# Delta solve in halves with paired key features, late weight loads moved into the attention, and a reordered channel mix

**Profiler page.** How to read it: one execution, slowest core, us unless ns; L and a number is a source line. 1 busy time by engine, 2 the same in 40 slices (tenths; PEclk the granted TensorE clock), 3 DMA queues, 4 the chain that set the end, 5 groups by cost and what they waited for, 6 DMA issues and landing times. The chain is left out here.

```text
span 4118.0 us, 153476 instructions
## 1 busy us (share of the span) xinstructions
PE 3572.1 (87%) x53687; PEld 2518.6 (61%) x53687; DVE 3116.7 (76%) x11539; ACT 2360.2 (57%) x6928; POOL 1731.4 (42%) x2544
## 2 busy tenths in 40 slices
PE   5779999999999977889888898988888887588886
PEld 5646666666666655666666666666666666434444
DVE  5746555555555565999999999999999999567776
ACT  3546666666666655666666666666666664233332
POOL 3437666666676653122222222222222222444444
PEclk9979999999999999999999999999999998899999
DMA  4000000000000003122212222221222122200001
GB/s 108 0 0 1 1 0 0 0 0 0 0 0 0 1 20 70 34 44 44 45 37 44 44 40 43 44 44 36 47 43 45 35 47 41 55 1 0 0 0 42
DMA packets 354298, 108.85 MB, mean 26 GB/s; under 512 B 291641, under 2 KB 344401, under 8 KB 353745
## 3 DMA queue, kind: packets, MB, share of 16 engines
q1 hardware_dynamic: 351456, 100.17, 11.6%
q10 hardware_dynamic: 2288, 1.18, 0.1%
HBM read 54.09 MB, written 47.19 MB: 25 GB/s over the span
## 5 line engine op out<-in xcount | busy, mean ns | idle before, releaser
L723 POOL TENSOR_SCALAR soft_probs<-soft_probs,soft_inv 128x128 f32<-128x128 f32 (+1 forms) x1024 | 763.2, 763 | 384.4 <-DVE soft_inv L765 384.4
L1385 ACT COPY delta_featT<-delta_ps_f 128x512 f32<-128x512 f32 x1024 | 580.4, 617 | 404.6 <-PE delta_ps_f L1500 404.3
L821 ACT ACTIVATE soft_probs<-soft_probs,soft_neg_max 128x128 f32<-128x128 f32 (+1 forms) x1024 | 452.4, 444 | 341.4 <-DVE soft_neg_max L781 341.4
L759 DVE COPY soft_probsT<-soft_ps_t 128x768 f32<-128x768 f32 x256 | 245.1, 957 | 477.6 <-PE soft_ps_t L899 477.6
L1500 PE MATMUL delta_ps_f<-const_ident,delta_feat_k 128*128 128x128 f32 x2048 | 423.6, 289 | 126.4 <-issue 64.8
L1224 DVE SCALAR_TENSOR_TENSOR delta_feat_q<-delta_y_q 128x256 f32<-128x256 f32 x1024 | 500.5, 489 | 23.4 <-ACT delta_y_k L1411 21.4
L1231 DVE TENSOR_TENSOR delta_feat_k<-delta_y_k 128x256 f32<-128x256 f32 x1024 | 431.7, 422 | 0.0
L1500 PE MATMUL delta_ps_f<-const_ident,delta_feat_q 128*128 128x128 f32 x2048 | 393.4, 274 | 0.1
L1485 PE MATMUL delta_ps_j<-w_delta_qkvb,delta_hT 128*128 128x512 f32 x768 | 385.4, 610 | 0.5 <-ACT delta_hT L1402 0.5
L1323 DVE TENSOR_TENSOR delta_products<-delta_solved,delta_coeff 128x31 f32<-128x31 f32 (+15 forms) x992 | 376.5, 380 | 5.9
L1514 PE MATMUL delta_ps_g<-delta_featT 128*32 128x65 f32 x16384 | 351.1, 224 | 27.7 <-issue 20.7
(11 more groups left out here) (283 smaller groups left out, 7936.8 us busy)
## 6 DMA issues: line engine op xcount, KB each, us to landing
delta_lanes<-scratch_gram SPq DMA_DIRECT2D x64, 272.0 KB, 3.8
scratch_solved<-delta_solved SPq DMA_DIRECT2D x64, 256.0 KB, 3.3
delta_inverse<-scratch_solved SPq DMA_DIRECT2D x256, 64.0 KB, 2.3
scratch_gram<-delta_gram SPq DMA_DIRECT2D x128, 68.0 KB
scratch_gram<-delta_gram SPq DMA_DIRECT2D x256, 34.0 KB, 2.2
scratch_before<-residual SPq DMA_DIRECT2D x32, 128.0 KB, 1.8
scratch_after<-residual SPq DMA_DIRECT2D x256, 16.0 KB, 1.5
residual<-scratch_after SPq DMA_DIRECT2D x32, 128.0 KB, 2.1
```

Source lines behind the costliest of these rows:

```text
L723: pool.tensor_scalar(probs[w][:, i, cols], probs[w][:, i, cols], inv[w][:, i, j:j + 1], None, ALU.mult).then_inc(probs_ready, 1)
L821: mm = act.activation(probs[w][:, i, cols], probs[w][:, i, cols], ACT.Exp, scale=-1.0, bias=neg_max[w][:, i, j:j + 1], accum_out=sums[w][: ...
L1385: act.copy(featT[i][:, :, :].rearrange("p n (c s) -> p c n s", c=2)[:, :, :, 0:L], ps_f[i][:, :].rearrange("p (c n s) -> p c n s", c=2, s= ...
```

**Starting point.**

| | before |
|---|---|
| time, median of 3 (lowest, highest) | 4116.86 us (4116.69, 4120.9) |
| profiled execution, its own time | 4119.84 us |
| its span | 4118.0 us, granted clock 0.976 |
| busy share of the span PE / DVE / ACT / POOL | 87% / 76% / 57% / 42% |
| 1500 to 1550 us (second mix), busy of 50 us: PE / DVE / ACT / POOL | 34.21 / 36.70 / 28.95 / 29.10 |
| 1900 to 3300 us (delta attention), busy of 1400 us: PE / DVE / ACT / POOL | 1242.93 / 1324.20 / 907.56 / 364.69 |
| VectorE's wait for `lanes` in 1900 to 3300 us | 35.0 us in 24 waits |
| TensorE's waits for the query features there (PE ps_f <- DVE feat_q) | 44.3 us in 56 waits |

**Computes.**

```
# channel mix, on xn = layernorm(x)
xr = mu_r * xn + (1 - mu_r) * xn_prev
xk = mu_k * xn + (1 - mu_k) * xn_prev
x  = x + sigmoid(xr @ W_r.T) * (relu(xk @ W_k.T)**2 @ W_v.T)

# delta attention: the axis of 32 is the sequence, 256 sequences, 16 heads of 64
hk = [relu(hk), relu(-hk)]; hk = [hk*roll(hk,1), hk*roll(hk,2)]; hk /= hk.sum()   # hq alike
key_denom[s] = sum_d (cumsum(hk)[s-1] * hk[s]); key_denom[0] = 1
hb = sigmoid(hb) * key_denom; hk = hk / (key_denom + EPS)
for t in range(32):
    new_v = b[t] * (v[t] - k[t] @ W); W += outer(k[t], new_v); out[t] = q[t] @ W
out = SCALE * out / (sum_d cumsum_k * q + EPS)
```

**Change tried.** Four things. (1) The late weight loads leave the first stage's SyncE program; in the attention SyncE issues two of them behind each load of an item of x, and SyncE no longer waits there for the first loads of x. (2) In the channel mix VectorE does `ln_apply` of item s-1 as the last thing of step s instead of the first; ScalarE and TensorE go through their items from the oldest to the youngest. (3) The solve works on the lower triangle by halves: the three 128x1024 operations ahead of the chain of columns become pieces of 256 and 512 elements, the coefficients become one of 512 and one of 256, and three small operations become two; 14 preparing operations become 16. (4) The key features of the two heads of a slot are one operation; the solve's operations stand in a slot in up to three groups, ahead of the key features and ahead of each head's query features, and in slot 6, which starts an item's solve, behind all features.

```diff
             with nc.allow_non_contiguous_dma(reason="bias columns, a few hundred words each"):
                 for dst, src in early[0::2]:
                     sp.dma_start(dst, src).then_inc(loaded, 16)
-                for done in heads_in:
-                    sp.wait_ge(done, 16)
                 for u in range(2):
                     cols = slice(TB * (sum(HEAD) + u), TB * (sum(HEAD) + u + 1))
                     sp.dma_start(residual[:, cols, :], x_tiles[:, cols, :]).then_inc(x_in[u], 16)
-                for dst, src in late:
-                    sp.dma_start(dst, src).then_inc(late_in, 16)
 
         @block.scalar
         def _(act):
@@ -275,7 +270,7 @@
             dve.tensor_tensor(weight["sign"][:, :], weight["sign"][:, :], ps_fold[:, P:2 * P], ALU.subtract)
 
 
-def decayed_attention(nc, x, residual, const, weight, heads_in, x_in):
+def decayed_attention(nc, x, residual, const, weight, heads_in, x_in, late, late_in):
 
 
     LAG = 4
...
@@ -303,12 +298,14 @@
         @block.sync
         def _(sp):
 
-            item = lambda b: x[bass.ds(b, 1)].rearrange("b (j p) d -> p (b j) d", p=P)
             head = sum(HEAD)
-            with sp.Fori(0, (B - head) // 2 - 1) as i:
-                for u in range(2):
-                    sp.wait_ge(x_in[u], 16 * (i + 1))
-                    sp.dma_start(tiles(residual, 2 * i + (head + 2 + u)), item(2 * i + (head + 2 + u))).then_inc(x_in[u], 16)
+            share = -(-len(late) // (B - head - 2))
+            with nc.allow_non_contiguous_dma(reason="bias columns, a few hundred words each"):
+                for n, b in enumerate(range(head + 2, B)):
+                    sp.wait_ge(x_in[b % 2], 16 * (n // 2 + 1))
+                    sp.dma_start(tiles(residual, b), x[b:b + 1].rearrange("b (j p) d -> p (b j) d", p=P)).then_inc(x_in[b % 2], 16)
+                    for dst, src in late[share * n:share * (n + 1)]:
+                        sp.dma_start(dst, src).then_inc(late_in, 16)
 
         @block.gpsimd
         def _(pool):
...
@@ -467,6 +464,8 @@
 
             def step(s, u, live):
                 if live(0):
+                    if begun(s - 1):
+                        pool.wait_ge(rstd_done, count(s - 1, 2))
...
@@ -480,12 +479,9 @@
             dve.wait_ge(zeroed, 4)
 
             def step(s, u, live):
-                if live(1):
-                    dve.wait_ge(rstd_done, count(s - 1, 2))
-                    if begun(s - 3):
-                        dve.wait_ge(xt_turned, count(s - 3))
-                    ln_apply(dve, xn[1 - u], tiles(residual, s - 1), mv[1 - u], rstd[1 - u], xn_ready)
                 if live(0):
+                    if begun(s - 1):
+                        dve.wait_ge(ln_done, count(s - 1, 4))
                     ln_stats(dve, tiles(residual, s), stats, mv[u], ln_done, s)
                 if live(4):
                     dve.wait_ge(o_done, count(s - 4))
@@ -500,6 +496,11 @@
                         dve.wait_ge(r_done, count(s - 4))
                     dve.scalar_tensor_tensor(out=xr[u][:, :], in0=xT[u][:, 1:1 + S], scalar=weight["mix_mu_r"][:, 0:1],
                                              in1=xs[u][:, 0:S], op0=ALU.mult, op1=ALU.add).then_inc(mixed, 1)
+                if live(1):
+                    dve.wait_ge(rstd_done, count(s - 1, 2))
+                    if begun(s - 3):
+                        dve.wait_ge(xt_turned, count(s - 3))
+                    ln_apply(dve, xn[1 - u], tiles(residual, s - 1), mv[1 - u], rstd[1 - u], xn_ready)
             pipelined(dve, B, LAG, step)
 
         @block.scalar
...
                         act.wait_ge(o_done, count(s - 5))
                     act.activation(ka[1 - u][:, :], kr[1 - u][:, :], ACT.Square).then_inc(ka_ready, 1)
+                    act.wait_ge(r_done, count(s - 3))
+                    if begun(s - 5):
+                        act.wait_ge(gated_ready, count(s - 5))
+                    act.activation(gate[1 - u][:, :], ps_r[1 - u][:, 0:S], ACT.Sigmoid).then_inc(gate_ready, 1)
+                if live(2):
+                    act.wait_ge(k_done, count(s - 2))
+                    if begun(s - 4):
+                        act.wait_ge(ka_ready, count(s - 4))
+                    act.activation(kr[u][:, :], ps_k[u][:, 0:S], ACT.Relu).then_inc(kr_ready, 1)
                 if live(1):
                     act.wait_ge(xt_turned, count(s - 1))
...
                     if begun(s - 3):
@@ -517,16 +527,6 @@
                         act.wait_ge(k_done, count(s - 3))
                     act.copy(xT[1 - u][:, 1:1 + S], ps_x[1 - u][:, 0:S])
                     act.activation(xs[1 - u][:, 1:1 + S], ps_x[1 - u][:, 0:S], ACT.Copy, scale=weight["mix_nu_r"][:, 0:1]).then_inc(xs_ready, 1)
-                if live(2):
...
@@ -534,18 +534,6 @@
             wr, wk_before, wv, wk_own = (weight["sq_a"][:, i, :] for i in (3, 4, 5, 6))
 
             def step(s, u, live):
-                if live(1):
-                    pe.wait_ge(xn_ready, count(s - 1, 2))
-                    if begun(s - 3):
-                        pe.wait_ge(xs_ready, count(s - 3))
-                    pe.transpose(ps_x[1 - u][:, 0:P], xn[1 - u][:, 0, :], const["ident"][:, :])
...
                 if live(3):
                     pe.wait_ge(mixed, count(s - 3))
                     if begun(s - 5):
@@ -557,6 +545,18 @@
                         pe.wait_ge(gated_ready, count(s - 5))
                     pe.matmul(ps_o[1 - u][:, 0:D], ka[1 - u][:, 0:P], wv, start=True, stop=True)
                     pe.matmul(ps_o[1 - u][:, D:2 * D], ka[1 - u][:, P:S], wv, start=True, stop=True).then_inc(o_done, 1)
...
+                if live(2):
+                    pe.wait_ge(xs_ready, count(s - 2))
+                    if begun(s - 4):
+                        pe.wait_ge(kr_ready, count(s - 4))
+                    pe.matmul(ps_k[u][:, 0:S], wk_own, xT[u][:, 1:1 + S], start=True, stop=False)
+                    pe.matmul(ps_k[u][:, 0:S], wk_before, xT[u][:, 0:S], start=False, stop=True).then_inc(k_done, 1)
+                if live(1):
+                    pe.wait_ge(xn_ready, count(s - 1, 2))
+                    if begun(s - 3):
+                        pe.wait_ge(xs_ready, count(s - 3))
+                    pe.transpose(ps_x[1 - u][:, 0:P], xn[1 - u][:, 0, :], const["ident"][:, :])
+                    pe.transpose(ps_x[1 - u][:, P:S], xn[1 - u][:, 1, :], const["ident"][:, :]).then_inc(xt_turned, 1)
...
@@ -965,11 +965,11 @@
     LATE = ["Q12", "Q13", "Ta0", "Tb0", "O0", "Ta1", "Tb1", "O1"]
 
     COLUMNS = L - 1
-    PREPARE = 14
+    PREPARE = 16
     LANE_OPS = PREPARE + 2 * COLUMNS
 
-    OPS_TO = {6: 2, 7: 4, 8: 13, 9: 18, 10: 26, 11: 31, 12: 36, 13: 41, 14: 46, 15: 51}
-    OPS_NEXT = {0: 56, 1: 62, 2: 68, 3: 76}
+    OPS_TO = {6: 3, 7: 6, 8: 14, 9: 20, 10: 28, 11: 33, 12: 38, 13: 43, 14: 48, 15: 53}
+    OPS_NEXT = {0: 58, 1: 64, 2: 70, 3: 78}
     DEN_SLOT, O_SLOT, STATS_SLOT, APPLY_SLOT, AGAIN_SLOT = {13: 0, 2: 1}, {4: 0, 7: 1}, 2, 11, 14
     w_qkvb = weight["delta_qkvb"][:, :].rearrange("p (h c) -> p h c", c=QKVB)
...
@@ -1210,6 +1210,11 @@
                 a = t[:, i, 0:F]
                 return bass.AP(a.tensor, a.offset, [a.ap[0], [1, 2], a.ap[1]])
 
+            def windows_of_two(t, i):
+
+                a = t[:, i, 0:F]
+                return bass.AP(a.tensor, a.offset, [a.ap[0], [2 + F, 2], [1, 2], a.ap[1]])
...
-            def k_features(item, V, i):
-
-                unit = 2 * V + i
+            def k_features(item, V):
+
+                unit = 2 * V
+                ring, at = unit % RING, unit % HS
                 t = y[(V // 4) % 2]["k"]
-                dve.tensor_tensor(feat["k"][:, unit % RING, :, :], t[:, unit % HS, 2:2 + F].unsqueeze(1).broadcast_to([P, 2, F]),
-                                  windows(t, unit % HS), ALU.mult).then_inc(k_feat, 1)
+                dve.tensor_tensor(feat["k"][:, ring:ring + 2, :, :], t[:, at:at + 2, 2:2 + F].unsqueeze(2).broadcast_to([P, 2, 2, F]),
+                                  windows_of_two(t, at), ALU.mult).then_inc(k_feat, 2)
...
             def solve_op(item, n, w):
 
-                across = lambda t: t.unsqueeze(1).broadcast_to([P, L, L])
+                HALF = L // 2
+                low_rows = ((slice(0, HALF), slice(0, HALF)), (slice(HALF, L), slice(0, L)))
+
+                def on_diagonal(t):
+
+                    a = t[:, 0:1]
+                    return bass.AP(a.tensor, a.offset, [a.ap[0], [HALF * (L + 1), 2], [L, HALF], [1, HALF]])
+
                 square = lambda t: t[:, :].rearrange("p (t s) -> p t s", t=L)
                 scaled_g = square(products)
...
-                if n == 1:
-                    dve.tensor_tensor(scaled_g, G, across(isk), ALU.mult).then_inc(lane_done, 1)
-                elif n == 2:
-                    dve.tensor_tensor(scaled_g, scaled_g, square(const["strict32"]), ALU.mult).then_inc(lane_done, 1)
+                if n in (1, 2):
+                    rows_of, cols_of = low_rows[n - 1]
```

(59 more changed lines are left out.)

**Predicted.** The prediction took late loads to bound the start, a wait loop the channel mix, and VectorE the delta attention, with TensorE close behind. Savings of 25, 23 and 80 us sum to 128 us: 3989 us, range 3950 to 4045.

**Outcome.** The kernel now needs 1.2% less time.

| | before | after |
|---|---|---|
| time, median of 4 | 4117.38 us | 4068.19 us |
| ratio, 95% interval | | 0.9877 (0.9865 to 0.9889) |
| span of the profiled execution | 4118.0 us | 4063.6 us, granted clock 0.975 |

The account below looks back on a forecast made before the run.

Parts of the forecast that it names:

- The start: First stage into attention: VectorE idles 26.5 us until SyncE issues the last late load; moving these loads saves 25 us.
- The wait for the solve's data: Delta attention: the first solve operation waits 1.3 to 1.5 us an item; moved behind the features it no longer waits.
- The paired key features: Delta attention on VectorE: one operation for two heads' key features saves 1.1 us an item, sixteen times 0.07.
- The solve operations side by side: Delta attention on VectorE: a dozen more adjacent solve operations pay about 0.1 us each for dependence, costing 1.2 us an item.
- The halves and the fused small operations: Delta attention's solve on VectorE: halves save about 1.4 us an item, fused small operations 0.2.
- TensorE: Delta attention: TensorE, at 89% behind VectorE, keeps some of the 93 us with its load and feature queue, leaving 80.
- The sum of a step: Delta attention: savings less the dependence cost leave 2.9 us an item of about 59 us, 93 us over 32 items.
- The rival, that stalls behind GpSimd took the gain: Delta attention, posed with the follow-ups: dependence is cheap, VectorE's stalls took the saving; splitting keys gives about 4103 us; no chance given.
- The channel mix: Both mixes: the wait for GpSimd's rstd goes, a new 2.85 us loop replaces steps of about 3.2 us, saving 23 us.

**Why the prediction had the direction right and the size wrong.**

The kernel got 49 us faster, in the forecast direction, where 128 us were forecast. The main cause of the gain is that the late weight loads no longer hold up the start (25 us) and that the delta attention's step is 0.7 us shorter (22 us). In the two profiled executions 58 of the missing us are missing in the delta attention and 18 in the mixes. The main cause of the shortfall is that the new order on VectorE, with the key features paired and the solve's operations in three groups a slot, puts 21 more solve operations a step straight behind the one that each waits for. With the key features split again, one solve operation ahead of each feature and the rest behind them, the kernel takes 52 us less (ratio to the kernel before 0.9751 instead of 0.9877).

- **The start (forecast 25 us): right.** The attention's first statistics moved from 38.22 to 12.55 us, and the first mix began 24.8 us sooner. VectorE waits 0.7 us for items of x in both kernels, so two weight loads behind each item did not hold it up. The two timelines show this; no run put the loads back alone, nor the removed wait for the first loads of x.
- **The wait for the solve's data (forecast 1.3 to 1.5 us a step): right, but partly exchanged.** 35.0 us in 24 waits went to nothing. With the keys first in a slot, VectorE now waits 11.4 us in all, 0.5 us a step, for ScalarE's key input. All waits together fell by 1.1 us a step.
- **The paired key features (forecast 1.1 us a step): right as such.** 16 of them take 9.7 us from start to start, the 32 of before took 10.9 (waits left out).
- **The solve operations side by side (forecast a cost of 1.2 us for a dozen): the step of the prediction that failed most.** The size of one was right, 0.11 us; their number was not. Four features in a slot separated five groups of solve operations, and three separate four, of which the new loop uses three; pairs went from 15 to 36 a step, 21 more and 2.4 us. That is more than the pairing saved. With all operations of a slot in one group, 61 pairs, the same work took 107 us more than the changed kernel (ratio to the kernel before 1.0138), which shows the cost of the order by itself: of the 3.7 us more a step there, 2.8 are pairs. How many of the 21 come from the pairing and how many from the place left empty behind the features was not measured. Each of these operations both reads what the one before wrote and waits for its semaphore; no run tells the two apart.
- **The halves and the fused small operations (forecast 1.4 and 0.2 us a step): too large.** With the solve back in whole operations the kernel took 23 us more, 0.9 us a step in the trace. Counted from start to start, a 512-element operation is 0.60 us, one of 256 is 0.34 and one of 1024 is 1.14: 2.5 us for the five pieces ahead of the small operations, where three whole operations take 3.4, and 0.94 for the two pieces of the coefficients where the whole takes 1.14. That is 1.1 us for the halves, not 1.4, before any stall. The coefficients gained nothing in the event: from start to start they went from 1.39 to 1.92 us a step, and their pieces of 512 and 256 have mean records of 1.13 and 0.83 us, stretched while GpSimd works.
- **TensorE (forecast to keep 13 us of the gain): not seen.** With the key features split again TensorE is busy for 92% of the delta attention, against 91% after the change, while the step is 1.6 us shorter, so TensorE did not set the step.
- **The sum of a step:** waits -1.1, key features -1.2, pairs +2.4 and stalls -0.1 come to nothing. What is left of the measured -0.7 us (59.10 to 58.38) is the solve's shorter operations, close to the 0.9 us that they were worth when they were put back. Forecast was -2.9.
- **The rival, that stalls behind GpSimd took the gain:** they are 4.9 us a step before, 4.8 after, and 5.0 with the keys split. They only change the operation that they hit.
- **The channel mix (forecast 23 us for both, measured 1.1 and 3.6): the loop was taken too short.** That the wait for GpSimd's rstd would go was right; the new loop was estimated at 2.85 us a step and is 3.03, against 3.21 before in the second mix and 3.17 in the first. It runs through ScalarE's square, the output and the key matmuls, and ScalarE's relu and two copies: in the step from 1507.71 us, 0.90 us from relu to square, 0.48 to the output matmuls, 1.69 to the next relu. The key matmuls stand behind the output matmuls, which wait for the square, and ScalarE waits 1.4 us in each step for them. Of the 0.14 to 0.18 us a step that stay, filling and emptying the pipeline took back more than half in the first mix: its second to fourth normalisations are followed by the next after 3.3 to 3.7 us (2.6 before), and the last two `mix_gated` lie 3.0 and 2.5 us apart (1.8 and 1.0 before). With the key matmuls ahead of the output matmuls the step is 2.72 us and the kernel takes 17 us less than with the change alone.

The Trainium skill, page "VectorE: DVE Perf Modes", section "The DRAIN you can't avoid", says that a semaphore after each of a row of VectorE copies costs nothing extra, and the row for chained operations in its section "Rules for kernel authors" says to minimise their count and not the semaphores. Taken over to the solve, by that rule its order would not matter. The traces here do not agree for operations that each wait for the one before: 0.44 us from start to start against 0.34 for a solve operation of the same size with a feature ahead or behind, and 107 us for the order alone.

**What to carry to other kernels.**

On VectorE, independent operations between the links of a dependent chain are worth something by themselves, here 0.11 us a link: before merging two of them, count the side-by-side links that this makes, and not only the instruction that it saves. Take the size of an operation from start to start, not from the length of its record. When a reordering breaks a loop of waits, walk the new order round all engines and time that loop before booking the wait as gained.

**What the runs showed of the hardware that was not expected.**

A solve operation straight behind the one that it waits for starts 0.03 us after the end of that one's record; behind a feature, or a feature behind it, the start is 0.08 us before that end. The Trainium skill, page "Perfetto Trace Analysis", section "Per-instruction lifecycle: what the profiler-reported window actually captures", puts a VectorE record's end at the acknowledged write and lets the next operation fetch before that. The 0.08 us of overlap, and its absence where an operation waits for the one before, agree with it.

A GpSimd operation can hold VectorE for most of its length. Timeline of before, then of after:

```profile
2502.89 1.95 POOL L1120 TENSOR_TENSOR delta_o<-delta_o,delta_den 128x1024 f32<-128x1024 f32 x1 [8.26 <-DVE delta_den L1252]
2503.00 2.12 DVE L1224 SCALAR_TENSOR_TENSOR delta_feat_q<-delta_y_q 128x256 f32<-128x256 f32 x1
```

```profile
2518.34 1.95 POOL L1120 TENSOR_TENSOR delta_o<-delta_o,delta_den 128x1024 f32<-128x1024 f32 x1 [7.13 <-DVE delta_den L1258]
2518.56 2.00 DVE L1339 TENSOR_TENSOR delta_products<-delta_solved,delta_coeff 128x255 f32<-128x255 f32 x1
```

A query feature of 0.42 us took 2.12 and a product of 0.41 us took 2.00, beside GpSimd operations of 1.95 us, and each ended 0.28 us after GpSimd's. The Trainium skill, page "SBUF — State Buffer", section "SBUF: two separate sides", describes the port pair that the two engines share as an exclusive lock held for the whole instruction; these rows agree. What the kernel would gain without such stalls, 4.9 us a step, was not tried.
